# Row of chunk columns: 32-bit values in packed groups of seven against 16-bit values in aligned groups of eight

### What is the reference?

```python
edge_index = stack([src, dst])                 # 40,000 edges, 1,250 nodes, dst sorted
x = x + gnn(layernorm(x), edge_index)          # x: 1250 x 1024, float32
x = x + ffn(layernorm(x))

def gcn_conv(x, W, b):                         # twice: 1024 -> 1500, relu, 1500 -> 1024
    h = x @ W
    norm = inv_sqrt_deg[src] * inv_sqrt_deg[dst]
    return segment_sum(h[src] * norm[:, None], dst) + b
# ffn: base = x @ W.T, plus a low-rank term (ranks 1, 2, 4, 8) picked per row by the top-1 of a softmax
```

### Which lines change?

The row is laid out anew. Before, it held 45 x 7 values of 32 bits with nothing between, so that groups begin 28 bytes apart; with what is carved ahead of it, the row begins 12 bytes past a multiple of 16, and so groups 43, 39, 35 and each fourth one below them begin on a multiple of 16 bytes, and the others 4, 8 or 12 bytes past one. After, it holds 45 groups of eight 16-bit values, each 16 bytes on a multiple of 16; the eighth value is a zero that no product uses. ScalarE writes the row as before in one instruction, now as 16-bit values with a gap in each group, VectorE clears the gaps once at the start, and each load fills eight registers and not seven.

```diff
-                words = n * (2 if dt != F16 else 1)
+                words = n * (1 if dt in (F16, I16) else 2)
...
-        place_row = c.take(NG * KG, I32)
+        c.at = -(-c.at // 8) * 8
+        place_row = c.take(NG * KROW, I16).rearrange("p (g i) -> p g i", i=KROW)
...
-            for o in (small[:], gate[:]):
+            for o in (small[:], gate[:], place_row[0:1, :, KG:KROW]):
                 V.memset(o, 0.0).then_inc(S_["cleared"], 1)
...
-            A(place_row[0:1, :], bank[5][0:1, 0:NG * KG], ACT.Copy, scale=2.0).then_inc(S_["places_made"], 1)
+            A(place_row[0:1, :, 0:KG], bank[5][0:1, 0:NG * KG].rearrange("p (g i) -> p g i", i=KG), ACT.Copy, scale=2.0)\
+                .then_inc(S_["places_made"], 1)
...
-            pe.wait_ge(S_["cleared"], 7)
+            pe.wait_ge(S_["cleared"], 8)
...
-                place = [[pe.alloc_register(f"place{h}_{i}") for i in range(KG)] for h in range(2)]
+                place = [[pe.alloc_register(f"place{h}_{i}") for i in range(KROW)] for h in range(2)]
...
-                pe.load(place[0][0:NCH - KG * (NG - 1)], place_row[0:1, KG * (NG - 1):NCH])
+                pe.load(place[0], place_row[0:1, NG - 1, :])
...
-                        pe.load(place[(st + 1) % 2], place_row[0:1, KG * (g - 1):KG * g])
+                        pe.load(place[(st + 1) % 2], place_row[0:1, g - 1, :])
```

More of the change, by code:

```diff
@@ L25 @@
 I32 = mybir.dt.int32
+I16 = mybir.dt.int16
 AX_X = mybir.AxisListType.X
@@ L61 @@
 KG = 7
+KROW = 8
 KRING = 4 * KG
```

### What does the profiler show before the change?

One profiled execution on the slowest core, in us unless ns is written; L12 is line 12 of the kernel. 1 busy time (PEld: TensorE's weight loads), 2 busy tenths in 40 slices (PEclk: granted clock), 3 DMA queues, 4 the chain that ended last, 5 costly groups with the idle time before them and its releaser, 6 DMA issues.

```text
span 808.5 us, 11007 instructions
## 1 busy us (share of the span) xinstructions
PE 727.6 (90%) x4182; PEld 407.3 (50%) x4182; DVE 314.6 (39%) x705; ACT 307.6 (38%) x605; POOL 110.8 (14%) x152
## 2 busy tenths in 40 slices
PE   3566666799979999999999999999899999989997
PEld 2455455455534555555644444445355568434443
DVE  6465333323446201133421011002877667953222
ACT  5445444336645757547542124312034335200000
POOL 4228734000000000000000000000910010300000
PEclk9555555699989999999999999999999999999999
DMA  5300000215344231204201013102421022011111
GB/s 183 137 3 2 3 4 1 81 41 157 100 137 131 79 105 56 94 18 140 97 14 28 15 53 109 61 1 78 177 66 63 1 89 79 1 53 52 53 53 46
DMA packets 20269, 53.75 MB, mean 66 GB/s; under 512 B 4151, under 2 KB 6967, under 8 KB 20208
## 3 DMA queue, kind: packets, MB, share of 16 engines
q1 hardware_dynamic: 18256, 46.40, 18.1%
q0 software_dynamic: 1952, 6.49, 2.1%
HBM read 47.52 MB, written 5.12 MB: 65 GB/s over the span
## 4 chain that ended last, share of the span: by engine, by line
PE 69%; DVE 10%; ACT 9%; DMA 5%; issue 4%; SPq 1%; POOL 0%; ACTq 0%; DVEq 0%
PE psum L1675 19%; PE psum L1652 18%; PE psum L1765 10%; PE psum L1703 8%; PE psum L1528 5%; DMA stage<-in_W 4%; PE psum L1488 3%; ACT arena L1188 3%; PE psum L1449 2%; DVE arena L839 2%; ACT junk L1252 2%; ACT arena L1137 2%; DVE arena L991 1%; ACT arena L1249 1%; DMA arena<-arena 1%
## 5 line engine op out<-in xcount | busy, mean ns | idle before, releaser
L1652 PE MATMUL psum<-arena 128*128 128x417 f16 (+3 forms) x864 | 154.6, 340 | 1.9 <-DVE arena L860 1.9
L1675 PE MATMUL psum<-arena 128*128 128x512 f16 (+1 forms) x720 | 155.9, 379 | 0.0
L1652 PEld LDWEIGHTS psum<-arena 128*128 128x128 f16 (+1 forms) x864 | 85.9, 100 | 69.9 <-DVE arena L860 2.7
L1675 PEld LDWEIGHTS psum<-arena 128*128 128x128 f16 (+1 forms) x720 | 72.2, 100 | 82.7
L1765 PE MATMUL psum<-arena 128*128 128x512 f16 (+1 forms) x480 | 106.8, 383 | 0.6 <-DVE arena L1008 0.6
L1449 PE MATMUL psum<-adj,arena 128*128 128x417 f16 (+3 forms) x480 | 90.9, 350 | 4.9 <-DVE val L854 4.6
L1703 PE MATMUL psum<-arena,adj 128*128 128x512 f16 (+3 forms) x400 | 87.8, 379 | 0.0
L1528 PE MATMUL psum<-arena 128*128 128x130 f16 x313 | 49.8, 291 | 40.4 <-ACT arena L1188 30.3
L1765 PEld LDWEIGHTS psum<-arena 128*128 128x128 f16 (+1 forms) x480 | 48.5, 101 | 57.1 <-issue 2.3
L1449 PEld LDWEIGHTS psum<-adj,arena 128*128 128x128 f16 (+1 forms) x480 | 47.4, 100 | 45.7 <-DVE val L854 5.0
L595 POOL TENSOR_TENSOR arena<-arena,row_bc 128x1024 f32<-128x1024 f32 (+1 forms) x10 | 23.1, 2344 | 301.6 <-DMA arena<-in_x 301.6
(11 more groups left out here) (247 smaller groups left out, 696.3 us busy)
## 6 DMA issues: line engine op xcount, KB each, us to landing
stage<-in_W SPq DMA_DIRECT2D x32, 384.0 KB, 3.1
stage<-in_W SPq DMA_DIRECT2D x22, 512.0 KB, 3.4
arena<-in_x SPq DMA_DIRECT2D x18, 512.0 KB, 7.2
stage<-in_WT SPq DMA_DIRECT2D x12, 512.0 KB, 3.6
out<-arena POOLq DMA_DIRECT2D x9, 512.0 KB, 2.9
stage<-in_WpdT SPq DMA_DIRECT2D x16, 135.5 KB, 2.1
adj<-in_WT SPq DMA_DIRECT2D x4, 512.0 KB, 4.1
arena<-arena SPq DMA_DIRECT2D x60, 4.0 KB, 1.8
```

The lines of the kernel that those rows point to most:

```text
L1652: ins = T.matmul(bank[3 * (mt % 2) + j][0:m, 0:n], w1_slot[mt][:, wp, k, 0:m], t1T[tp][:, k, n0:n0 + n], start=(k == 0 and q == 0), stop=( ...
L1675: ins = T.matmul(bank[2 * (t % 3) + j][0:m, :], hT[hp][0:K, k, t * P:t * P + m], w2_slot[k][0:K, wp, j * 512:(j + 1) * 512], start=(k == 0 ...
```

### What were the times without the change?

| | |
|---|---|
| time, median of 3 runs | 811.18 us (811.1 to 812.27) |
| the profiled execution's own time | 810.3 us |
| its span | 808.5 us |
| PE busy | 727.6 us, 90% |
| DVE, ACT, POOL busy | 314.6, 307.6, 110.8 us |
| mean granted clock of TensorE | 0.914 |
| loads of chunk columns in the steps (L1520) | 44 |

### Faster or slower?

Change in run time: +1.9%.

The kernel took 826.21 us (median of 4 runs, 825.38 to 826.69) against 811.14 us before: a ratio of 1.019, 95% interval 1.0163 to 1.0217. It is 15.1 us slower, where 765 us was predicted. The span of the profiled execution went from 808.5 to 824.9 us.

What follows compares the result with a forecast made beforehand. The prediction took TensorE's queue to bound the 45 steps, with the load in each step idling it. From 811 us it took 38 for idle time and 8 for the clock: 765 us, range 742 to 797.

Steps and rivals of the forecast that it cites:

- what shares an access: In TensorE's register loads: an aligned line of eight 16-bit values comes in one access, so a load takes about 0.50 us.
- 0.31 us and 0.19 us per access: TensorE's register loads: 0.31 us and 0.19 us for each access, if four aligned 32-bit values come in one.
- The rival that it named: TensorE's loads: eight 16-bit values cost eight accesses, 1.83 us, giving about 824 us; chance of slower by over 0.2%, 0.14.
- That the load sets the pace: In each of 45 steps, the load between scores and products idles TensorE about 1 us; 38.1 us from 30 to 140 us.
- ScalarE's one-hot: L1188, blamed by the trace for TensorE's idle time in the steps; the prediction says it is for two steps later.
- the 43 us that TensorE idled: TensorE's idle time for the loads over the whole loop, some 43 us, which the path gets back.
- 5 of bubbles: Bubbles that remain in the loop, about 5 us, taken off the 43 us to leave 38 us.
- 8 for a higher clock: In the loop, a busier TensorE may get full clock, its work shrinking until ScalarE and GpSimd bind: 8 us more saved.
- the load hides behind the scores: In each step on TensorE's queue, a load of about 0.50 us hides behind the scores, down from 1.70 as a rule.

### Why was the prediction wrong?

**The cause.** The change makes every load of chunk columns into TensorE's registers dearer, and the load is on the path. Eight 16-bit values on an aligned 16-byte line take 1.92 us. Before, 33 of the 44 loads took 1.70 us and the 11 that began on a multiple of 16 bytes took 1.06. That is 84.4 us of loads in place of 67.8, 16.6 us more, and the kernel got 15.1 us slower (811.14 to 826.21 us). With the same groups of eight in 32-bit values, a load takes 0.59 us and the kernel 777.57 us against 809.61 before, so it is the width of the values that costs, not the number of registers. The queue holds each step's products back until the load has ended (they start 0.26 us later in the median), so the steps pay for all of it.

**The step that failed: what shares an access.** The prediction worked out 0.31 us and 0.19 us per access from loads of one, five and seven values, and took from the 1.06 us loads that an aligned 16-byte line comes at once. The trace showed that only for 32-bit values; the prediction carried it over to 16-bit ones and put the load at 0.50 us. The rival that it named, eight accesses, 1.83 us a load and 824 us, is what happened (1.92 and 826.2); its chance for a slower kernel was 0.14. The Trainium skill would have misled in the same direction: SBUF — State Buffer, section "Door 1: The DMA port swizzle", says that SBUF has 16-byte lines and that how far one can stride for free depends on the type, "4 fp32, 8 bf16"; for a register load the runs here bear out the four and not the eight.

**What the loads cost, by all runs.** 0.20 us and 0.215 us for each access fit the loads of two accesses and more within 0.04 us; the single value, at 0.49 to 0.50 us, comes out 0.08 us dearer. The number of accesses is inferred from the times; no counter shows it. In the table, on a line means that the load starts at a multiple of 16 bytes.

| values loaded | accesses | by the fit, us | measured, us |
|---|---|---|---|
| eight of 32 bits, on a line | 2 | 0.63 | 0.59 |
| seven of 32 bits, on a line | 4 | 1.06 | 1.06 |
| five of 32 bits, off a line | 5 | 1.28 | 1.25 |
| seven of 32 bits, off a line | 7 | 1.71 | 1.70 |
| seven of 16 bits, on a line | 7 | 1.71 | 1.69 |
| eight of 16 bits, on a line | 8 | 1.92 | 1.92 |
| eight of 32 bits, off a line | 8 | 1.92 | 1.94 |

The Trainium skill, Runtime: NRT & Kernel Launch, section "Instruction fetch mechanics", has "~200 ns/register" for a TENSOR_LOAD. The slope here, for loads from SBUF, is near that where each value has its own access, but eight registers in 0.59 us show that it isn't a price per register.

**That the load sets the pace: right.** The prediction said that TensorE idles for the load in each step, and not for ScalarE's one-hot, which the trace names. The loads account for the time of each kernel, once two waits of TensorE in the steps are added: the one for rows of features by DMA, and those for GpSimd's joins. Each column behind the sum gives the difference against the kernel before, in us; the last product tells the end of the steps.

| loads in the steps | sum of 44, us | loads | the two waits | last product starts | kernel |
|---|---|---|---|---|---|
| before | 67.8 | | | | |
| eight of 16 bits (the change) | 84.4 | +16.6 | -1.6 | +15.5 | +15.1 |
| eight of 32 bits, off a line | 85.1 | +17.3 | -2.3 | +15.1 | +16.7 |
| seven of 16 bits, on a line | 74.1 | +6.3 | -0.6 | +6.0 | +7.6 |
| seven of 32 bits, on a line | 46.5 | -21.3 | +2.4 | -19.2 | -19.1 |
| eight of 32 bits, on a line | 26.0 | -41.8 | +8.5 | -33.4 | -32.0 |

Loads and waits together give the last product's shift within 0.5 us in every row. The kernel's own difference, a median of several executions, lies up to 1.6 us off that shift; what is behind the steps took 657.6 to 658.9 us in the six profiled executions.

**What a short load is worth: 14 us too much, and not for the reasons given.** For loads of 0.50 us the prediction took off 46 us: the 43 us that TensorE idled, less 5 of bubbles, and 8 for a higher clock. With loads of 0.59 us, 4 us more in 44 loads, the kernel got 32.0 us shorter. Three things differ. The prediction assumed that the load hides behind the scores; it doesn't: at 0.59 us too the products wait for its end, so what came back was the shortening of the loads themselves, 41.8 us. Of that, 8.5 us went to other waits, 4.2 more for the rows of features and 4.3 for GpSimd's joins, where 5 us of bubbles had been allowed for. And the clock, which did rise (the products took 245 ns in the mean in place of 291), gave the steps 0.5 us at most and not 8: from a step's first product to the next load it takes 1.21 us in the median at either clock.

**Still open.** Why the products start 0.115 us apart at either clock wasn't tested; a register operation of 37 ns stands ahead of each on the queue. Whether four 32-bit words that hold eight 16-bit columns, unpacked by register arithmetic, would beat 0.59 us wasn't tried. Nor was a load tried that stands elsewhere in the order of the queue, or one so short that the scores outlast it. That several values share an access is the simplest account of the times, and stays inferred.

### What carries over to other kernels?

Look up register loads one by one in the trace, and compare their times by the start address and the width of what they read: here 32-bit values in groups of eight that start on a 16-byte line took 0.59 us, and the same number of narrower values, or the same values 4 bytes off, took 1.92 to 1.94. Here padding a group up to whole lines of 32-bit values paid, and packing it into fewer bytes didn't. To see whether such a load is on the path, compare its end with the start of the next matmul: the same short distance in every step (0.26 us here) says so, whatever releaser the trace names. And before counting on quicker matmuls, look at how far apart they start: here 0.115 us at either clock. A model fitted to values of one width says nothing about another: when a change rests on that, give the two outcomes more even chances.

### What did the runs show of the hardware that was not expected?

- A register load of eight values was faster than one of seven by 0.47 us (0.59 against 1.06), both starting on the same line with 32-bit values.
- A whole line inside a load that starts off a line isn't taken at once: eight 32-bit values starting 4 bytes past a line cost 1.94 us.
- The granted clock of the steps read 0.55 before and 1.00 after the change, while the products took 291 and 297 ns in the mean. With eight aligned 32-bit values it read 0.85 and they took 245 ns, so there the array did run quicker. The rows of the products in the steps, before, after, and with eight aligned 32-bit values (busy us, mean ns, idle before):

```profile
L1528 PE MATMUL psum<-arena 128*128 128x130 f16 x308 | 49.2, 291 | 40.4 <-ACT arena L1188 30.3 <-issue 6.8 <-DVE arena L748 3.1
...
L1532 PE MATMUL psum<-arena 128*128 128x130 f16 x312 | 50.0, 297 | 53.2 <-ACT arena L1192 46.4 <-issue 3.4 <-DVE arena L751 3.2
...
L1532 PE MATMUL psum<-arena 128*128 128x130 f16 x311 | 46.2, 245 | 14.5 <-issue 10.3 <-DVE arena L751 3.8
```

- The 1.00 of the kernel after is no reading of the clock. Its trace holds no entry of the clock before 170.4 us, and the view counts a stretch without one as 1.00; the kernel before has its first entry at 18.1 us. The mean over a whole execution seems open to the same error: seven executions of the kernel before read 0.912 to 0.916 six times and 0.992 once, at 808.7 to 810.5 us for all. How long the matmuls take is the surer sign.
